# A convolution and attention layer on eight cores: own places for the last units' tiles, VectorE in unit 7's chain, and new orders on every engine

### What is the reference?

```python
# x: 128 images, 512 channels, 14 x 14, float32; 4 heads of 128 channels
out = batchnorm(x, bn1)
qkv = pointwise(depthwise3x3(out))              # 512 -> 3 * 512 channels
q, k, v = split(qkv)
k, v = bilinear_to_7(k), bilinear_to_7(v)       # 14 x 14 -> 7 x 7
attn = softmax((q @ k.T + bias) * SCALE)        # per head: 196 x 49
o = attn @ v                                    # back to 512 channels, 14 x 14
out = pointwise_o(depthwise3x3(o)) + x
residue = out
out = relu(batchnorm(out, bn2))
return w_mlp @ out + residue
```

### Which lines change?

Units 5 and 7 (`LATE`) get places of their own: z goes to `y_sb`, and the mlp input's upper and lower halves go to the places of the value weights, which are no longer read by then. Unit 7's x goes to `x_in`, with semaphores of its own. Unit 7's output product is added to x by VectorE straight from PSUM (`residual` on VectorE, no `take_out`), and VectorE forms its lower halves (`lowh`). In the order of TensorE, the whole of unit 7's output products now stands ahead of the mlp products of unit 6. The orders of all engines, the order of the loads and the assignment of convolution tiles to the two streams are new; there are 84 spins where there were 99.

```diff
+LATE = (UNITS - 3, UNITS - 1)
+END = UNITS - 1
...
+        def res_at(u, t):
+            return x_in[:, PAIR * t:PAIR * (t + 1)] if u == UNITS - 1 else res[:, res_place(u, t), :]
+        def z_at(u, t):
+            return y_sb[:, t, 0:PAIR] if u in LATE else z_sb[:, t, :]
+        def h_at(part, u, t):
+            if u in LATE:
+                return (w_hi if part == "hi" else w_lo)["v"][:, PAIR * t:PAIR * (t + 1)]
+            return (h_hi if part == "hi" else h_lo)[:, t, :]
+        def unit_before(u):
+            return u - 2 if u > LATE[0] else u - 1
...
 # TensorE: bank freed by, and mlp input ready by
+                    elif kind == "OUT" and i == END:
+                        pe.wait_ge(r_dve, k + 1)
...
+                    if t == 0 and u == END:
+                        pe.wait_ge(loh_dve, s + 1)
...
 # TensorE: order of the first part
-            spin(13); run(conv_product, 0, 2, 4); spin(16); keys(0, 0); spin(2); back(0, 0, 0); back(0, 1, 0)
-            back(0, 2, 0); back(0, 3, 0); spin(4); run(scores, 0, 0, 2); keys(1, 0); spin(2); back(1, 0, 0)
-            back(1, 1, 0); back(1, 2, 0); back(1, 3, 0); spin(2); run(scores, 1, 0, 2); run(turn, 0, 0, 2); spin(6)
-            values(0); spin(9); attend(0, 0); values(1); attend(0, 1); spin(2); run(turn, 1, 0, 2); attend(1, 0)
-            spin(4); attend(1, 1); spin(28); keys(2, 0); values(2); back(2, 0, 0); spin(2); keys(2, 1); values(3)
+            spin(13); run(conv_product, 0, 2, 4); spin(14); keys(0, 0); spin(2); back(0, 0, 0); back(0, 1, 0)
+            back(0, 2, 0); back(0, 3, 0); spin(2); run(scores, 0, 0, 2); keys(1, 0); spin(2); back(1, 0, 0)
+            back(1, 1, 0); back(1, 2, 0); back(1, 3, 0); spin(2); scores(1, 0); run(turn, 0, 0, 2); scores(1, 1)
+            values(0); spin(3); attend(0, 0); spin(4); values(1); attend(0, 1); spin(4); run(turn, 1, 0, 2)
+            attend(1, 0); spin(4); attend(1, 1); spin(27); keys(2, 0); values(2); back(2, 0, 0); keys(2, 1); values(3)
...
 # TensorE: order of the last part
-            run(out_product, 5, 0, 3); mlp(4, 0); out_product(5, 3); run(mlp, 4, 1, 4); run(out_product, 6, 0, 3)
-            run(mlp, 5); out_product(6, 3); run(out_product, 7, 0, 3); run(mlp, 6); out_product(7, 3); run(mlp, 7)
+            out_product(4, 2); attend(7, 1); out_product(4, 3); run(out_product, 5); run(mlp, 4); run(out_product, 6)
+            run(mlp, 5); run(out_product, 7); run(mlp, 6); run(mlp, 7)
...
 # loads, first part
-            run(load_x, 0); load_keys(); run(load_x, 1, 0, 2); load_queries(); run(load_x, 1, 2, 4); load_x(2, 0)
-            load_raw(0); load_raw(1); load_raw(2); load_raw(3); load_raw(4); load_raw(5); run(load_x, 2, 1, 3)
+            run(load_x, 0, 0, 2); load_raw(0); load_x(0, 2); load_queries(); load_x(0, 3); run(load_x, 1, 0, 2)
+            load_keys(); load_bias(); run(load_x, 1, 2, 4); load_x(2, 0); load_raw(1); load_raw(2); load_raw(3)
...
 # loads of unit 7's x: after unit 1's stores, where they stood after unit 5's
+                if u == UNITS - 1:
+                    sp.wait_ge(norm_x, len(BLOCKS) * T)
...
 # ScalarE
             def take_out(u, t):
-                if u:
-                    act.wait_ge(loh_done, (u - 1) * T + t + 1)
+                if u == LATE[0]:
+                    act.wait_ge(scores_ready, 2 * PAIRS)
+                elif u:
+                    act.wait_ge(loh_done, unit_before(u) * T + t + 1)
...
             def relu(u, t):
-                act.wait_ge(r_done, u * T + t + 1)
+                if u == END:
+                    act.wait_ge(loh_done, unit_before(u) * T + t + 1)
+                    act.wait_ge(r_dve, t + 1)
+                else:
+                    act.wait_ge(r_done, u * T + t + 1)
...
             def highh(u, t):
-                if u:
-                    wait_product(act, "MLP", u - 1, T - 1)
+                if u == LATE[0]:
+                    wait_product(act, "V", PAIRS - 1, 0)
+                elif u:
+                    wait_product(act, "MLP", unit_before(u), T - 1)
...
-            run(norm, 0, 0, 2); first_tap(1, 0, 0); run(norm, 0, 2, 4); first_tap(1, 0, 1); run(norm, 1, 0, 2)
+            high_weights(0); run(norm, 0, 0, 2); first_tap(1, 0, 0); norm(0, 2); first_tap(1, 0, 1); norm(0, 3)
...
 # VectorE
+            def residual(u, t):
+                wait_product(dve, "OUT", u, t)
+                dve.wait_ge(res_ready[res_place(u, t)], 16 * (res_use(u, t) + 1))
+                nc.vector.tensor_tensor(res_at(u, t), mm_ps[:, bank(("OUT", u, t)), 0:PAIR], res_at(u, t),
+                                        ALU.add).then_inc(r_dve, 1)
+            def lowh(u, t):
+                dve.wait_ge(hih_done, u * T + t + 1)
+                nc.vector.tensor_tensor(h_at("lo", u, t), z_at(u, t), h_at("hi", u, t).bitcast(F32),
+                                        ALU.subtract).then_inc(loh_dve, 1)
...
+            taps(1, 3); turns(0, 11); taps(0, 2); residual(7, 0); residual(7, 1); lowh(7, 0); residual(7, 2)
+            lowh(7, 1); residual(7, 3); lowh(7, 2); lowh(7, 3); add_mlp(6, 0); add_mlp(6, 1); add_mlp(6, 2)
```

More of the change, by code:

```diff
@@ L47 @@
 BY_PE = [(0, 2), (0, 3)]
[L50 to L55, removed]
+STREAM = [[(1, 0, 0), (1, 1, 0), (1, 1, 2), (1, 2, 0), (1, 2, 2), (2, 0, 1), (2, 0, 3), (1, 3, 1), (1, 3, 3),
+           (2, 1, 0), (2, 1, 3), (1, 4, 1), (1, 4, 3), (2, 2, 0), (2, 2, 2), (2, 3, 1), (2, 3, 3), (2, 4, 1),
+           (2, 4, 3)],
+          [(1, 0, 1), (1, 1, 1), (1, 1, 3), (1, 2, 1), (1, 2, 3), (2, 0, 0), (2, 0, 2), (1, 3, 0), (1, 3, 2),
+           (2, 1, 1), (2, 1, 2), (1, 4, 0), (1, 4, 2), (2, 2, 1), (2, 2, 3), (2, 3, 0), (2, 3, 2), (2, 4, 0),
+           (2, 4, 2)]]
 def slot(c, n, t):
@@ L194, in build @@
         x_ready = [sem(f"x_ready{k}") for k in range(4)]
-        res_ready = [sem(f"res_ready{k}") for k in range(RES)]
-        stored = [sem(f"stored{k}") for k in range(RES)]
+        res_ready = [sem(f"res_ready{k}") for k in range(RES + T)]
+        stored = [sem(f"stored{k}") for k in range(RES + T)]
         norm_x = sem("norm_x")
@@ L493, in first @@
                 def first(s):
-                    if t == 0:
+                    if t == 0 and u == END:
+                        pe.wait_ge(loh_dve, s + 1)
+                    elif t == 0:
                         pe.wait_ge(loh_done, u * T + s + 1)
-                done(product(to, "m", lambda s: h_hi[:, s, :], lambda s: h_lo[:, s, :], t, first), "MLP", u, t)
-            spin(13); run(conv_product, 0, 2, 4); spin(16); keys(0, 0); spin(2); back(0, 0, 0); back(0, 1, 0)
-            back(0, 2, 0); back(0, 3, 0); spin(4); run(scores, 0, 0, 2); keys(1, 0); spin(2); back(1, 0, 0)
@@ L507, in _ @@
[L507 to L516, removed]
@@ L517, in _ @@
-            out_product(4, 1); attend(7, 0); out_product(4, 2); attend(7, 1); out_product(4, 3)
-            run(out_product, 5, 0, 3); mlp(4, 0); out_product(5, 3); run(mlp, 4, 1, 4); run(out_product, 6, 0, 3)
-            run(mlp, 5); out_product(6, 3); run(out_product, 7, 0, 3); run(mlp, 6); out_product(7, 3); run(mlp, 7)
+                done(product(to, "m", lambda s: h_at("hi", u, s), lambda s: h_at("lo", u, s), t, first), "MLP", u, t)
+            spin(13); run(conv_product, 0, 2, 4); spin(14); keys(0, 0); spin(2); back(0, 0, 0); back(0, 1, 0)
@@ new lines, in _ @@
+            spin(2); run(scores, 2, 0, 2); spin(5); scores(3, 0); out_product(0, 0); scores(3, 1); out_product(0, 1)
+            run(turn, 2, 0, 2); out_product(0, 2); attend(2, 0); out_product(0, 3); run(out_product, 1, 0, 3)
+            turn(3, 0); attend(2, 1); turn(3, 1); out_product(1, 3); run(mlp, 0, 0, 2); attend(3, 0); mlp(0, 2)
+            attend(3, 1); mlp(0, 3); run(keys, 3, 0, 2); back(3, 0, 0); back(3, 0, 1); back(3, 1, 0); back(3, 1, 1)
+            back(3, 2, 0); back(3, 2, 1); run(mlp, 1, 0, 2); back(3, 3, 0); back(3, 3, 1); run(mlp, 1, 2, 4)
@@ new lines, in _ @@
+            run(scores, 4, 0, 2); values(4); scores(5, 0); run(out_product, 2, 0, 2); values(5); turn(4, 0)
+            scores(5, 1); turn(4, 1); run(out_product, 2, 2, 4); run(out_product, 3, 0, 3); attend(4, 0)
+            out_product(3, 3); run(mlp, 2, 0, 2); turn(5, 0); attend(4, 1); turn(5, 1); mlp(2, 2); attend(5, 0)
+            mlp(2, 3); attend(5, 1); run(keys, 4, 0, 2); back(4, 0, 0); back(4, 0, 1); back(4, 1, 0); back(4, 1, 1)
+            back(4, 2, 0); back(4, 2, 1); back(4, 3, 0); back(4, 3, 1); mlp(3, 0); scores(6, 0); mlp(3, 1)
@@ L522, in _ @@
+            scores(6, 1); run(mlp, 3, 2, 4); run(scores, 7, 0, 2); run(turn, 6, 0, 2); values(6); out_product(4, 0)
+            attend(6, 0); values(7); turn(7, 0); attend(6, 1); turn(7, 1); out_product(4, 1); attend(7, 0)
+            out_product(4, 2); attend(7, 1); out_product(4, 3); run(out_product, 5); run(mlp, 4); run(out_product, 6)
+            run(mlp, 5); run(out_product, 7); run(mlp, 6); run(mlp, 7)
         @block.sync
@@ L553, in store @@
                 k = res_place(u, t)
```

(76 more changed lines are left out.)

133 lines of the change are left out of this document (35 added, 98 removed).

### What does the profiler show before the change?

One profiled execution on the slowest core, in us unless ns is written; L12 is line 12 of the kernel. 1 busy time (PEld: TensorE's weight loads), 2 busy tenths in 40 slices (PEclk: granted clock), 3 DMA queues, 4 the chain that ended last, 5 costly groups with the idle time before them and its releaser, 6 DMA issues.

```text
span 333.6 us, 5330 instructions; the slowest of 8 cores (328.0 to 333.6 us)
## 1 busy us (share of the span) xinstructions
PE 316.3 (95%) x1866; PEld 293.4 (88%) x1866; DVE 258.1 (77%) x353; ACT 195.5 (59%) x345; POOL 224.7 (67%) x220
## 2 busy tenths in 40 slices
PE   6986999899999999899999999999999999999976
PEld 5676999779889999799899998989989899999965
DVE  3998578997998999989999898598951689950202
ACT  4475828557555287894743776876245866846120
POOL 5189696298432599999534899975368568989240
PEclk9999699999999999999999999999999999999989
DMA  7976701602000002152600000230013102251411
GB/s 184 304 182 143 210 34 50 216 0 63 35 0 2 0 8 77 40 169 72 194 24 0 3 1 2 72 120 2 1 51 110 37 0 72 74 165 29 146 49 72
DMA packets 17466, 25.16 MB, mean 75 GB/s; under 512 B 5694, under 2 KB 14112, under 8 KB 17184
## 3 DMA queue, kind: packets, MB, share of 16 engines
q1 hardware_dynamic: 17440, 24.82, 25.3%
HBM read 18.40 MB, written 6.42 MB: 74 GB/s over the span
## 4 chain that ended last, share of the span: by engine, by line
PE 86%; DMA 4%; POOL 3%; DVE 2%; issue 2%; ACT 2%; SPq 0%; POOLq 0%; ACTq 0%
PE mm_ps L473 42%; PE att_ps L437 13%; PE mm_ps L424 8%; PE mm_ps L410 7%; PE mm_ps L395 6%; PE mm_ps L349 5%; PE att_ps L461 4%; DMA res<-w_out 2%; DVE conv_ps L835 2%; DMA x_in<-x 2%; PE mm_ps L450 1%; POOL bil L936 1%; POOL bil L941 1%; ACT y_sb L648 0%; SPq L534 0%
## 5 line engine op out<-in xcount | busy, mean ns | idle before, releaser
L835 DVE SCALAR_TENSOR_TENSOR conv_ps<-o_pad,par,conv_ps 128x364 f32<-128x364 f32 (+6 forms) x182 | 125.4, 755 | 24.5 <-ACT conv_ps L627 23.8
L835 DVE SCALAR_TENSOR_TENSOR conv_ps<-x_pad,par,conv_ps 128x728 f32<-128x728 f32 (+1 forms) x84 | 76.5, 951 | 6.8 <-ACT conv_ps L627 6.4
L956 POOL TENSOR_TENSOR o_lo<-y_stage,o_hi 128x784 fp32r<-128x784 f32 (+1 forms) x20 | 28.5, 1433 | 30.8 <-ACT o_hi L636 30.8
L473 PE MATMUL mm_ps<-h_hi,wm_hi 128*128 128x392 f32 x128 | 45.3, 354 | 2.3 <-POOL h_lo L980 2.0
L473 PE MATMUL mm_ps<-o_hi,wo_hi 128*128 128x392 f32 x128 | 44.7, 349 | 0.0
L437 PE MATMUL att_ps<-a_sb,y_sb 128*98 128x196 f32 x256 | 44.4, 331 | 0.2 <-ACT a_sb L676 0.2
L473 PE MATMUL mm_ps<-h_hi,wm_lo 128*128 128x392 f32 x128 | 44.3, 346 | 0.0
L473 PE MATMUL mm_ps<-h_lo,wm_hi 128*128 128x392 f32 x128 | 44.2, 346 | 0.0
L473 PE MATMUL mm_ps<-o_lo,wo_hi 128*128 128x392 f32 x128 | 43.6, 341 | 0.0
L473 PE MATMUL mm_ps<-o_hi,wo_lo 128*128 128x392 f32 x128 | 43.6, 340 | 0.0
L437 PEld LDWEIGHTS att_ps<-a_sb,y_sb 128*98 128x98 f32 x256 | 42.1, 166 | 1.1 <-issue 0.4
(11 more groups left out here) (78 smaller groups left out, 612.1 us busy)
## 6 DMA issues: line engine op xcount, KB each, us to landing
res<-x SPq DMA_DIRECT2D x32, 196.0 KB, 2.8
out<-res SPq DMA_DIRECT2D x32, 196.0 KB, 1.9
x_in<-x SPq DMA_DIRECT2D x12, 392.0 KB, 4.4
x_in<-x SPq DMA_DIRECT2D x8, 196.0 KB, 5.8
wk<-w_k SPq DMA_DIRECT2D x1, 1024.0 KB, 8.2
wq<-w_q SPq DMA_DIRECT2D x1, 1024.0 KB, 9.8
res<-w_v SPq DMA_DIRECT2D x4, 256.0 KB, 7.8
res<-w_out SPq DMA_DIRECT2D x4, 256.0 KB, 6.8
```

The lines of the kernel that those rows point to most:

```text
L473: last = nc.tensor.matmul(to[:, 0:PAIR], w[name][:, at:at + P], r(s), start=(s == 0 and m == 0), stop=(s == T - 1 and m == 2))
L835: nc.vector.scalar_tensor_tensor(out=dst[:, part, left:right], in0=covered(pad, images, dy, dx, r0, rows), scalar=taps[:, 9 * t + 3 * dy + ...
L956: nc.gpsimd.tensor_tensor(o_columns(o_lo, m, t), by_row(y_stage[:, slot(2, m, t), 0:G * rows * W], G), o_columns(o_hi, m, t).bitcast(F32), ...
```

### How fast was the old version?

| | before |
|---|---|
| median of 3 runs | 335.44 us |
| the profiled execution's own time | 335.38 us |
| its span, slowest core (all cores 328.0 to 333.6) | 333.6 us |
| PE busy | 316.3 us, 95% |
| DVE busy | 258.1 us, 77% |
| ACT busy | 195.5 us, 59% |
| POOL busy | 224.7 us, 67% |
| PE's share of the chain that ended last | 86% |

### What happened to the run time?

New time over old: 0.9901, so faster.

| | before | changed |
|---|---|---|
| median of 4 executions | 335.25 us (334.80 to 335.56) | 332.12 us (331.44, 331.94, 332.29 and 351.16) |
| ratio, 95% interval, without the 351.16 | | 0.9901 (0.9879 to 0.9923) |
| the profiled execution's own time | 335.38 us | 332.29 us |
| its span, slowest core (all cores) | 333.6 us (328.0 to 333.6) | 330.6 us (327.3 to 330.6) |
| PE busy | 316.3 us | 314.2 us |

The change takes 3.1 us, about half of the 6.1 us forecast (335.4 to 329.3); with the three short executions alone (median 331.94) it is 3.3 us.

A forecast was written before the change was run, and what follows sets the result against it. The prediction took the first convolutions to bound the kernel until 111.92 us, then TensorE. From 335.4 us it took 4.1 for the end and 2.0 for the start, giving 329.3 us, range 326.0 to 334.0.

The forecast's parts named there:

- TensorE stands for 4.1 us at the end, and all of it goes: After the last output product: TensorE stands from 317.60 to 321.74 us, and the change removes the whole 4.1 us.
- Unit 6's four mlp products, 8.5 us, cover unit 7's chain of 2.4 us: Near the end: unit 7's output products move ahead of these four, whose 8.5 us cover its chain of about 2.4 us.
- Own places take away the wait for unit 6's tiles: At the end: places of its own remove the wait for unit 6's tiles, as part of the 4.1 us gain.
- VectorE's shorter chain: Unit 7 at the end: addition from PSUM 0.57, relu 0.72, copy 0.5, rest lower half; about 2.4 us.
- The start gains 2 us net: At the start: loads of x move ahead of the keys; the early weight copy costs about 1 us; 2 us net gain.
- The strongest way to the other side: First convolutions 3 us later, TensorE's clock low for longer, new middle waits 3 us: 337.5 us; slower had chance 0.09.
- Fewer spins as a sign of gain: At the start: 84 spins for 99, 15 being 3.5 us; a saving only where VectorE's idle 11 us shrink.
- The middle gives nothing net: After 112 us: small waits of 0.5 us here and there may come and go, nothing net.

### Why was the prediction right in direction and too large?

The main cause: TensorE no longer waits for unit 7's tiles at the end, which made the end of the kernel 4.5 us shorter on most cores (from the last attention matmul to the end 66.1 us, before 70.6), and the part ahead of it became 1.5 us longer on the slowest core (264.5 against 263.0) and 2.8 us on the median core, where a gain of 2 us was forecast. The kernel went from 335.25 to 332.12 us.

- **TensorE stands for 4.1 us at the end, and all of it goes.** The size was nearly right, 4.5 us on six cores and 3.0 on the two others, but by luck; the reading behind it was wrong. The chain of waits shows who ended last, not whether TensorE stood: in those 4.1 us it ran eight matmuls of the next product. Its own waits cost 2.5 us, and the slower starts behind them 0.3. Another 1.55 us came after them, when the granted clock fell to half, 1.2 GHz, for eleven matmuls. The forecast had no term for that.
- **Unit 6's four mlp products, 8.5 us, cover unit 7's chain of 2.4 us.** Right (four times the 2.16 us of the forecast are 8.6). In the changed kernel the last tile's chain took 2.5 us, from its addition at 310.46 us to the end of its lower half at 313.0, while unit 6's last mlp product was only added at 319.0:

```profile
312.43 0.57 DVE L936 TENSOR_TENSOR wv_lo<-y_sb,wv_hi 128x392 fp32r<-128x392 f32 x1 [0.93 <-ACT wv_hi L768]
...
319.03 0.57 DVE L925 TENSOR_TENSOR res<-mm_ps,res 128x392 f32<-128x392 f32 x1 [1.58 <-PE mm_ps L498]
```

- **Own places take away the wait for unit 6's tiles.** Right, and needed: with the order alone in the kernel before, the part behind the last attention matmul stayed at 69.6 to 70.3 us and the time did not move (356.0 against 355.0 us, both at a lower clock; ratio 1.0018, 0.9985 to 1.0051). What held it was x: GpSimd's additions waited 7.29 and 0.79 us for loads into places that units 5 and 6 still held. With places and VectorE's chain but the old order that part took 67.3 us. The gain is not a sum of parts: places with the short chain are worth 1.8 us at full clock, the order 1.2 us on top, the order alone nothing. Places without VectorE's chain, and with the order, are worth nearly as much (next point).
- **VectorE's shorter chain.** With 8.5 us of cover its length is nearly without effect. The chain by ScalarE and GpSimd, with ScalarE's copy first, took 332.31 us against 331.89. With the copy behind unit 6's relu the part behind the last attention matmul took 1.2 to 1.9 us more, for a bank of PSUM that was not freed.
- **The start gains 2 us net: 3 us from the new order of loads and convolutions, less about 1 for the early weight copy.** This is the step that failed: the 3 us were about nothing, and the copy cost about 1.5. ScalarE's queue now begins with a copy that on the slowest core waits 6.23 us for a weight load, issued behind two loads of x, and the two normalisations behind it had their x long before (they ran at 5.49 us in the kernel before):

```profile
10.08 0.63 ACT L781 ACTIVATE wv_hi<-res 128x512 fp32r<-128x512 f32 x1 [6.23 <-DMA res<-w_v]
10.62 1.33 ACT L641 ACTIVATE o_pad<-x_in,bn_shift,bn_scale 128x392 f32<-128x392 f32 x2
11.85 0.56 ACT L659 ACTIVATE conv_ps<-o_pad,par 128x392 f32<-128x392 f32 x1
```

  VectorE's first tap moved from 7.33 (core 6) to 12.44 us (core 3), 5.1 us; over all cores it moved from 7.2 to 7.9 us to 9.4 to 12.4. TensorE waited 6.8 us before its first convolution product, and its granted clock was 0.74 on average over the first 20 us. The first line is VectorE before, the second TensorE changed:

```profile
7.33 1.85 DVE L835 SCALAR_TENSOR_TENSOR conv_ps<-o_pad,par,conv_ps 128x364 f32<-128x364 f32 x3 [1.88 <-ACT conv_ps L627]
```
```profile
PE mm_ps L403 <- ACT o_pad L641: 6.8, 1, 6.8
```

  The new order of loads and the two streams do win some back: VectorE was busy for 19.40 of the next 20 us where it had been for 15.43. But over 40 us it did 28.43 us of work against 29.02, so there was no gain left to pass on. With the copy moved back alone the kernel took 330.35 us against 331.89, and the median core's last attention matmul was at 260.4, as in the kernel before (260.1). So without the copy the new head is worth about nothing on the median core, where 3 us were assumed ahead of the copy's cost. One reason shows in the same run: the third tile of x, now loaded behind the early weight, was normalised at 7.9 to 10.9 us instead of 7.1 to 8.1, and the four cores that got it last were 1.2 us or more behind the others at the last attention matmul. That this load is the cause is not shown, as no run moved it alone.
- **The strongest way to the other side** had the weight copy and the later keys delay the first convolutions by 3 us. That mechanism came, with 5.1 us at VectorE's first tap, but only 1.5 to 2.8 us of it reached the last attention matmul, and no new waits of 3 us in the middle joined it. (Its 337.5 us do not follow from its terms: 335.4 - 4.1 + 3 + 3 is 337.3, with the lower clock unpriced.)
- **Fewer spins as a sign of gain.** They were not. Fifteen spins less is 3.5 us less filling, but the last spin ran at 106.1 us on the median core before and at 108.3 in the changed kernel. No run removed spins alone, so what became of their time is not shown.
- **The middle gives nothing net.** Nearly right: from the last spin to the last attention matmul it took 154.0 us on core 6 before, and 154.6 on core 3 changed, 0.6 us more.

### What carries over to other kernels?

Before a wait in the chain is priced, look at the bottleneck engine's own timeline there: what it still ran inside the wait, and at what granted clock it ran afterwards. An order that hides a chain needs the places (and the free PSUM banks) that let the chain run ahead; without them it gains nothing. The first instruction of an in-order queue should wait for nothing that arrives later than what the instructions behind it need.

### What did the runs show of the hardware?

- A fall of TensorE's clock can follow short waits and add to their price. Two waits of 1.33 and 0.63 us were followed 0.8 us later by 3.5 us at half the granted clock on core 6 and in the same way on five other cores; on core 1 the same two waits (1.34 and 0.63 us), and on core 0, were followed by full clock to the end. The price of the same waits was 3.0 or 4.5 us. With the order alone in the kernel before, a wait of 1.9 us was followed by such a fall on two of six cores. In two profiles of the changed kernel, which has no such waits there, none of 16 cores lost the clock in this phase. What decides which cores lose it is open.
- Cores that run the same program differ by 3 us and more up to the last attention matmul (261.3 to 264.5 us in the changed kernel). The first convolution product began at 10.2 to 13.2 us there, at 8.0 to 9.0 us before. The later the weight of ScalarE's first copy landed, the later the core was at its last attention matmul: on the three cores where the copy started at 7.1 to 7.8 us that was at 261.3 to 261.5 us, on the five at 8.4 to 10.1 at 262.7 to 264.5. The slowest core sets the time, so a change to the loads is to be read on all cores.
